# Expert loads issued by ScalarE, and the low part of the expert weights made by GpSimd in one operation

## What was changed

The loads of the experts move from SyncE's program into ScalarE's, each behind the ScalarE operation at which its tiles are known to be free; SyncE keeps the pads and the rows. The pads no longer stand between experts 1 and 2 in one queue. The four VectorE operations of 128x512 a round that made the low part become one GpSimd operation of 128x2048, behind the scatter of rows. ScalarE's copy of the high part moves ahead of `copy_x2T` and `copy_logits`.

```diff
--- before.py
+++ after.py
@@ -416,7 +416,7 @@
 
                 def split_experts(e):
                     if 0 < e <= E:
-                        sp.wait_ge(ew_low, KC * e)
+                        sp.wait_ge(ew_low, e)
                         for n, part in enumerate((high_part, raw_part[(e - 1) % 2])):
                             sp.dma_start(ew_rows[e - 1][:, n * KC * D:(n + 1) * KC * D], part.bitcast(F32)).then_inc(ew_saved, 16)
                     if e + 1 < E:
@@ -456,29 +456,10 @@
                 sp.wait_ge(ew_saved, 32 * E)
                 sp.dma_start(bias, b_exp.rearrange("e d -> (e d)").unsqueeze(0).to_broadcast([P, E * D])
                              .rearrange("p (e d) -> p e d", e=E)).then_inc(gate_loaded, 16)
-
-                def load_expert(e):
-                    sp.dma_start(ew[:, e].rearrange("p s c d -> p (s c d)").bitcast(F32), ew_rows[e]).then_inc(ew_loaded[e // AHEAD], 16)
-
-                sp.wait_ge(kv_ready, B)
-                sp.wait_ge(k_split, 2 * B)
-                sp.wait_ge(q_split, B)
-                load_expert(0)
-                load_expert(1)
                 sp.wait_ge(fill_ready, 2)
                 for e in range(E):
                     row = sp.value_load(fill_at[:, e:e + 1], min_val=0, max_val=SPARE - PADS)
                     sp.dma_start(xg_rows[bass.ds(row, PADS), :], blank_c).then_inc(padded, 16)
-                sp.wait_ge(wo_done, B)
-                sp.wait_ge(pv_done, 2 * B)
-                for e in range(2, 5):
-                    load_expert(e)
-                sp.wait_ge(x1_ready, B)
-                sp.wait_ge(xq_done, B)
-                load_expert(5)
-                sp.wait_ge(stx_done, B)
-                load_expert(6)
-                load_expert(7)
 
                 def load_rows(i):
                     if i >= 3:
@@ -566,6 +547,9 @@
                         for pair in range(2):
                             nc.scalar.activation(xprobs[:, 2 * pair:2 * pair + 2].rearrange("k s j q -> k s (j q)"),
                                                  scores4[:, 2 * pair:2 * pair + 2], ACT.Exp, scale=CROSS_SCALE).then_inc(expx_done, 1)
+                        if d == B - 1:
+                            load_expert(6)
+                            load_expert(7)
                     if live(b):
                         act.wait_ge(kt_done, b + 1)
                         copy(kT[:].rearrange("p a g t -> p (a g t)"), G[2][:, 0:4 * T]).then_inc(kt_read, 1)
@@ -577,19 +561,32 @@
                     if live(b):
                         act.wait_ge(q1t_done, b + 1)
                         copy(qT[:, 1], G[1][:, 0:J * T].rearrange("p (j t) -> p j t", j=J)).then_inc(q1t_read, 1)
-                    if live(e):
-                        copy_x2T(e)
-                        copy_logits(e)
+                        if b == B - 1:
+                            act.wait_ge(kv_ready, B)
+                            act.wait_ge(k_split, 2 * B)
+                            act.wait_ge(q_split, B)
+                            load_expert(0)
+                            load_expert(1)
                     if 0 <= it - SPLIT_FROM < E:
                         act.wait_ge(ew_raw[it % 2], 16 * ((it - SPLIT_FROM) // 2 + 1))
                         act.wait_ge(ew_saved, 32 * (it - SPLIT_FROM))
                         copy(high_part, raw_part[it % 2]).then_inc(ew_high, 1)
+                    if live(e):
+                        copy_x2T(e)
+                        copy_logits(e)
                     if live(b):
                         act.wait_ge(mt_done, b + 1)
                         copy(maxT[:], SC[0][:, 0:J * T]).then_inc(mt_read, 1)
                     if live(c):
                         act.wait_ge(x1t_done, c + 1)
                         copy(x1T_hi[:], G[1][:, 0:KC * T].rearrange("p (c t) -> p c t", c=KC)).then_inc(x1t_high, 1)
+                        if c == B - 1:
+                            act.wait_ge(pv_done, 2 * B)
+                            act.wait_ge(wo_done, B)
+                            act.wait_ge(x1_ready, B)
+                            load_expert(2)
+                            load_expert(3)
+                            load_expert(4)
                         act.wait_ge(xv_done, c + 1)
                         copy(xv[:], G[2][0:T, :].rearrange("t (h d) -> t h d", d=XD)).then_inc(xv_copied, 1)
                     if live(d):
@@ -616,6 +613,8 @@
                     if live(c):
                         act.wait_ge(xq_done, c + 1)
                         copy(xq_tok[:], G[1][0:T, :]).then_inc(xq_copied, 1)
+                        if c == B - 1:
+                            load_expert(5)
                     if live(e):
                         top_gate(e)
                     if live(b):
@@ -624,6 +623,9 @@
                     if live(c):
                         act.wait_ge(xqt_done, c + 1)
                         copy(xqT_hi[:], G[3][:, 0:XC * T].rearrange("p (c t) -> p c t", c=XC)).then_inc(xqt_high, 1)
+
+                def load_expert(e):
+                    nc.scalar.dma_start(ew[:, e].rearrange("p s c d -> p (s c d)").bitcast(F32), ew_rows[e]).then_inc(ew_loaded[e // AHEAD], 16)
 
                 def copy_x2T(e):
                     act.wait_ge(x2t_done, e + 1)
@@ -730,6 +732,10 @@
                                                     k_parts[:, 0, :, dup, :].bitcast(F32), ALU.subtract).then_inc(k_split, 1)
                     if live(e):
                         send_rows(e)
+                    if 0 <= it - SPLIT_FROM < E:
+                        part = raw_part[it % 2]
+                        pool.wait_ge(ew_high, it - SPLIT_FROM + 1)
+                        nc.gpsimd.tensor_tensor(part.bitcast(F32R), part, high_part.bitcast(F32), ALU.subtract).then_inc(ew_low, 1)
                     if live(b):
                         pool.wait_ge(c_high, b + 1)
                         nc.gpsimd.tensor_tensor(cT_lo[:], cT_in[:], cT_hi[:].bitcast(F32), ALU.subtract).then_inc(c_split, 1)
@@ -904,7 +910,6 @@
                     if live(c):
                         dve.wait_ge(x1t_high, c + 1)
                         low_chunks(x1T_lo, G[1], x1T_hi).then_inc(x1t_split, 1)
-                    low_chunk(it, 0)
                     if live(a):
                         dve.wait_ge(k_ready, a + 1)
                         dve.wait_ge(q_ready, a + 1)
@@ -926,11 +931,9 @@
                         dve.wait_ge(fill_done, 1)
                         v.tensor_copy(fill_at, FILLED[0:1]).then_inc(fill_ready, 1)
                         v.tensor_scalar(settled, SETTLED[0:1], 1.0 - BLK, None, ALU.add).then_inc(fill_ready, 1)
-                    low_chunk(it, 1)
                     if live(a):
                         dve.wait_ge(q_high, a + 1)
                         low_part(q_parts[:, :, 1, :], qk[:, 0:D].rearrange("t (h d) -> t h d", d=HD), q_parts[:, :, 0, :]).then_inc(q_split, 1)
-                    low_chunk(it, 2)
                     if it == 0:
                         for n in ("o", "xkv", "xq"):
                             split_weight(n)
@@ -960,7 +963,6 @@
                         dve.wait_ge(pv_done, 2 * a)
                         v.tensor_tensor(v_now, G[0][0:T, KVW:2 * KVW].rearrange("t (g h d) -> t g h d", g=2, d=HD),
                                         bias_qkv[:, QKW:QKVW].rearrange("t (g h d) -> t g h d", g=2, d=HD), ALU.add).then_inc(kv_ready, 1)
-                    low_chunk(it, 3)
 
                 def second_norm(e):
                     if e == 0:
@@ -969,12 +971,6 @@
                     dve.wait_ge(scattered[e % 2], 32 * (e // 2))
                     v.tensor_scalar(x2_rows[e % 2][:, 0:D], summed_y[:], ymoments[:, 0:1], yrstd[:], ALU.subtract, ALU.mult)\
                         .then_inc(x2_ready, 1)
-
-                def low_chunk(it, k):
-                    if 0 <= it - SPLIT_FROM < E:
-                        part = raw_part[it % 2][:, k * D:(k + 1) * D]
-                        dve.wait_ge(ew_high, it - SPLIT_FROM + 1)
-                        v.tensor_tensor(part.bitcast(F32R), part, high_part[:, k * D:(k + 1) * D].bitcast(F32), ALU.subtract).then_inc(ew_low, 1)
 
                 row_of_strip = row_max[:].rearrange("q j (s r) -> q s j r", s=4)
```

## The program it belongs to

```python
x = _layernorm(x + attn(x, ...))                  # 16 x 100 x 512
x = _layernorm(x + xattn(x, ctx_512, ...))
# the experts
logits = jnp.einsum('td,ed->te', xf, gate_w)      # 1600 x 8
top_w, top_i = jax.lax.top_k(logits, 2)
top_w = jax.nn.softmax(top_w)
gates = jnp.zeros((T, 8)).at[jnp.arange(T)[:, None], top_i].set(top_w)
y = jnp.einsum('td,edo->eto', xf, expert_w) + expert_b[:, None, :]   # expert_w: 8 x 512 x 512
x = _layernorm(x + jnp.einsum('te,eto->to', gates, y))
```

## Baseline

| what | value |
|---|---|
| median of 3 executions | 761.27 us (760.11 to 763.78) |
| the profiled execution | 760.48 us |
| its span | 758.7 us |
| PE busy | 616.1 us (81%) |
| DVE busy | 486.3 us (64%) |
| ACT busy | 285.9 us (38%) |
| POOL busy | 264.3 us (35%) |
| chain that ended last | PE 69%, DVE 13%, DMA 5%, ACT 5% |

### One profiled run, no edit

How to read it: one execution, slowest core, us unless ns; L and a number is a source line. 1 busy time by engine, 2 the same in 40 slices (tenths; PEclk the granted TensorE clock), 3 DMA queues, 4 the chain that set the end, 5 groups by cost and what they waited for, 6 DMA issues and landing times.

```text
span 758.7 us, 14836 instructions
## 1 busy us (share of the span) xinstructions
PE 616.1 (81%) x5571; PEld 442.3 (58%) x5571; DVE 486.3 (64%) x909; ACT 285.9 (38%) x535; POOL 264.3 (35%) x331
## 2 busy tenths in 40 slices
PE   1389999999998999989999899989862098999800
PEld 0257577676675766657666576766641076888700
DVE  2565478787777787877878787885551046555436
ACT  3342442543535445254443535423310023333304
POOL 1322132333433333333323433331211056777524
PEclk9667899999999999999999999998965589999955
DMA  8301200203051532525144040082099925555386
GB/s 265 102 21 25 104 24 17 87 25 93 21 185 47 189 122 93 182 59 190 67 147 148 25 146 27 12 306 76 1 322 377 395 94 157 170 170 170 113 310 222
DMA packets 40807, 100.64 MB, mean 133 GB/s; under 512 B 16377, under 2 KB 16762, under 8 KB 37378
## 3 DMA queue, kind: packets, MB, share of 16 engines
q1 hardware_dynamic: 35106, 84.54, 32.3%
q0 software_dynamic: 5632, 15.16, 5.8%
HBM read 64.48 MB, written 43.58 MB: 142 GB/s over the span
## 4 chain that ended last, share of the span: by engine, by line
PE 69%; DVE 13%; DMA 5%; ACT 5%; issue 2%; SPq 0%; POOL 0%; POOLq 0%; ACTq 0%; DVEq 0%
PE banks L238 13%; PE banks L240 13%; PE banks L239 13%; DMA xs<-xg_rows 4%; PE banks L1100 3%; DVE xrow_max L820 3%; PE banks L1126 3%; PE banks L1090 3%; PE banks L1153 3%; PE banks L1142 2%; PE banks L1149 2%; PE banks L1110 2%; ACT w_landing L519 2%; PE banks L1330 2%; PE banks L1196 2%
## 5 line engine op out<-in xcount | busy, mean ns | idle before, releaser
L820 DVE TENSOR_REDUCE row_max<-banks 100x16 fp32r<-100x1600 f32 x32 | 58.3, 1821 | 18.9 <-PE banks L1110 18.9
L238 PE MATMUL banks<-w_qkv_hi,xT_hi 128*100 128x512 f32 (+1 forms) x128 | 45.8, 358 | 16.7 <-ACT route_r L519 16.7
L238 PE MATMUL banks<-ew,xsT_hi 128*128 x128 | 54.0, 422 | 4.5 <-issue 3.7
L729 POOL TENSOR_TENSOR k_parts<-qk,k_parts 100x128 fp32r<-100x128 f32 x32 | 18.8, 608 | 93.8 <-ACT k_parts L519 93.8
L761 POOL TENSOR_TENSOR ys<-xs,w_landing 128x512 f32<-128x512 f32 x32 | 41.4, 1294 | 27.7 <-DMA xs<-xg_rows 26.9
L240 PE MATMUL banks<-ew,xsT_lo 128*128 x128 | 50.9, 398 | 0.0
L239 PE MATMUL banks<-ew,xsT_hi 128*128 x128 | 50.9, 397 | 0.0
L642 ACT ACTIVATE probs<-banks 100x800 f32<-100x800 f32 x64 | 50.1, 839 | 1.7 <-PE banks L1120 1.1
L876 DVE RECIPROCAL recip<-banks 128x400 f32<-128x400 f32 x16 | 42.5, 2659 | 12.1 <-PE banks L1196 12.1
L668 ACT ACTIVATE ys<-ys,gate 128x512 f32<-128x512 f32 x32 | 23.1, 723 | 64.8 <-DVE ys L1068 58.9
L1357 PE MATMUL banks<-ident,xs 128*128 128x128 f32 x128 | 20.0, 283 | 32.5 <-DMA xs<-xg_rows 32.5
(11 more groups left out here) (229 smaller groups left out, 1734.4 us busy)
## 6 DMA issues: line engine op xcount, KB each, us to landing
ew_rows<-w_landing SPq DMA_DIRECT2D x16, 1024.0 KB, 5.3
ew<-ew_rows SPq DMA_DIRECT2D x8, 2048.0 KB, 26.8
xs<-xg_rows SPq DMA_DIRECT2D x32, 264.0 KB
w_landing<-in_w_exp SPq DMA_DIRECT2D x8, 1024.0 KB, 5.4
xg_rows<-in_blank SPq DMA_DIRECT2D x8, 792.0 KB, 10.3
xT_in<-in_xT SPq DMA_DIRECT2D x16, 200.0 KB, 4.9
xin<-in_x SPq DMA_DIRECT2D x16, 200.0 KB
first<-yt_rows SPq DMA_DIRECT2D x12, 256.0 KB, 5.4
```

What stands on the lines that cost most here:

```text
L238: nc.tensor.matmul(out, a_hi, b_hi, start=first, stop=False)
L820: return v.reduce_max(dst, scores4.rearrange("q s (j k) -> q s j k", j=J), AX_X)
```

## Timing with the edit

Faster: a run takes 3.9% less time than it did.

| | before | after |
|---|---|---|
| median | 760.69 us (757.15 to 771.53, 10 executions) | 731.18 us (727.43 to 738.82, 10 executions) |
| ratio | | 0.9607, 95% interval 0.9581 to 0.9634 |
| span of the profiled execution | 758.7 us | 728.2 us |
| PE busy | 616.1 us (81%) | 617.8 us (85%) |
| DVE busy | 486.3 us | 467.7 us |

What follows compares the result with a forecast made beforehand. The prediction took a ring of PE, DVE and ACT to bound the splitting rounds, and rows queued behind pads and loads the experts' start. 761 - 10 (rounds) - 20 (start) + 1 (issuing) = 732 us, range 716 to 750.

Steps and rivals of the forecast that it cites:

- a shorter splitting round: Eight rounds that split an expert's weights: splitting costs about 2.4 us each, 19 us in all, of which 10 come back.
- an earlier start of the experts: Before the expert blocks: earlier loads and rows behind the pads alone let PE start at about 589 instead of 609, 20 us less.
- the 743 us of its gain: Expectation for low part and copy alone: splitting rounds fall to 30.33 us, start of the experts unchanged, about 743 us.
- The ceiling: Splitting rounds: no more than splitting's cost can come back, about 2.4 us a round, 19 us over eight.
- DVE's four pieces: Splitting rounds: DVE makes the low part in four pieces of 683 ns, 2.7 us a round.
- experts 2 to 4 filling a hole of the traffic: Ahead of the pads: loads of experts 2 to 4 start at about 542 us, in a hole of the DMA traffic.
- rows that wait for the pads alone: Start of the experts: first rows queue behind the pads only; before, they came behind pads and six loads, 31.6 us later.
- ScalarE's cost of issuing: ScalarE's program: issuing the expert loads was to cost about 1 us.
- Nothing behind it changes: Behind the start of the experts: no change in time was forecast.

## Looking back

### Why the prediction came out right, and where two of its terms were off

The forecast was 732 us, within 716 to 750; 731.18 us were measured. Its two mechanisms, a shorter splitting round and an earlier start of the experts, are the ones that the runs show. Their terms were mis-sized in opposite directions: the first gave 16.9 us where 10 were forecast, the second 14.0 where 20 were forecast. That the sum came within 1 us is luck.

**The main cause of the outcome.** The kernel went from 760.69 to 731.18 us by two gains that hardly depend on each other. With the low part on GpSimd and ScalarE's copy earlier, eight rounds in which an expert's weights are split became 2.11 us shorter each, 16.9 us. With the experts' loads issued earlier and on a queue of their own, the time from the first norm of the last sequence (15) to the first expert product fell from 68.82 to 54.86 us, 14.0 us. With the low part and the copy alone the kernel took 749.45 us (ratio 0.9818), with the loads alone 747.95 us (0.9852); in each of the two profiles one of the two stretches had moved and the other not (rounds of 30.32 us with 68.08 us to the product; rounds of 32.44 us with 55.95). That the first of the two times is above the 743 us of its gain goes with the clock: two of its four executions ran at a mean granted clock of 0.888 and took 752.64 and 754.43 us, the others at 0.899 and 0.905 and took 746.26 and 743.86 us.

**The splitting rounds: right mechanism, term too small.** The prediction put the cost of splitting at 2.4 us a round, 19 us, and kept 10 of them, because it expected GpSimd's long operation to overrun its idle time by 1.3 us, and ScalarE's earlier copy to wait until the parts of the expert before were stored. What failed is the step from there to a loss of 9 us: both happened, and neither reached PE. GpSimd's operation took 4.55 us and pushed the context split and the norm's small operations to 420.8 and 421.1 us, but 1.77 us of idle time were left ahead of its next work. The copy waited 2.5 to 4.6 us for the store, in the 5.4 us that ScalarE had stood idle before x2T. All of the cost came back: splitting rounds take 30.33 us, as long as full rounds without splitting. The ceiling was also read 2 us too high, as the pair of rounds it was compared with (60.1 us) holds a shorter one, of 29.6 us.

**Which part of the edit it was.** The prediction named DVE's four pieces, 2.7 us a round, as what is taken away. The larger share was ScalarE's copy of 1.91 us, which stood between the logits and maxT, while PE waited for maxT. With that copy alone put back in its old place, the low part still on GpSimd, the splitting rounds took 31.56 us and the kernel 741.83 us: 1.23 of the 2.11 us a round. The rest, 0.88 us, is what the low part on GpSimd gives with the copy in its old place; of the 2.7 us of DVE's pieces only that much was on the path. What the copy gives with the low part left on DVE, and so whether GpSimd is needed at all, was not tried.

**The start of the experts: right mechanism, term too large.** The prediction let the eight pads and the first six experts end near 582 us on the time axis of the kernel before. It then allowed 7 us for GpSimd's two late scatters and the rows, with the first product at 589. The kernel after runs 19.3 us ahead at this place. Its six experts were in at 563.2 us and its pads at 563.8, where GpSimd's first late scatter, which waits for them, starts. That makes 582.5 and 583.1 on the old axis, as forecast. But the product came at 576.06 us, on the old axis 595.3. The step that failed is the one from the pads to the product, 12.2 us instead of 7. The late scatters are not on this path: the first rows were issued at 557.1 us, before the first late scatter at 563.8. What was priced too low is the wait for the rows: they pass experts 6 and 7 in the queue, but not on the DMA engines. The first two blocks (264 KB each) landed 4.8 and 11.0 us behind the pads, at 568.7 and 574.8 us, while experts 6 and 7 were being loaded. With those two experts loaded only after the rows, both blocks were in at most 1.1 us behind the pads, the product came 47.8 us behind the norm instead of 54.9, and the kernel took 724.8 us. That is 21.0 us less to the product than before, the size that was forecast.

The Trainium skill, in "DMA: Bandwidth & Descriptors", section "Queues, rings and completion order", says that every DMA engine takes packets in turn from all the queues that have work for it. The traces agree: beside the two experts on another queue the blocks came 4.8 and 11.0 us behind the pads, and at most 1.1 us without them.

**Own queue or earlier issue.** The prediction counted both, as experts 2 to 4 filling a hole of the traffic and as rows that wait for the pads alone. Each gives most of the gain by itself. With all loads on SyncE's queue but in the early order the product came 58.63 us behind the norm and the kernel took 734.33 us; with the loads on ScalarE's queue but late it was 56.98 us and 734.44 us; with both 54.86 us and 731.18 us. The hole was there: the DMA engines moved nothing in the 9 us ahead of the pads before, and 311 GB/s in the 8 us ahead of them after. Early issue starts the 19 MB of pads and experts some 8 us sooner; the own queue spares the rows the wait for the last 4.2 MB. Together they give 14.0 us instead of 10.2 + 11.8. The likely reason is the rate of the DMA engines, which moved 391 to 440 GB/s from 530 us until the rows were in; no run changed that rate.

**What the prediction left out or priced wrongly around them.** ScalarE's cost of issuing, 1 us, was not to be seen. From the norm of sequence 12 to that of 15, where experts 0 and 1 are issued, it is 88.7 us before and after. The other six are issued behind that norm, and ScalarE's last x2T comes 24.57 us behind it before and 24.58 after. "Nothing behind it changes" missed by 2.7 us, in which the clock has 2.3 (below); the same stretch took 152.3 us where only the low part and the copy were changed, so the loads didn't make it. And 2.3 us were gained ahead of the norm of sequence 4, where the change does nothing. All of it lies ahead of the norm of sequence 0, which comes between 69.7 and 72.8 us in the eight profiles, and no cause was sought.

### What to carry to other kernels

Ask of a long operation not how much busy time it takes from an engine but which wait ends right behind it in that engine's order: a copy of 1.9 us moved a few lines up, into idle time, was worth 1.23 us a round here, and 2.7 us of operations moved to another engine only 0.88. A second DMA queue lets a small transfer pass a large one in the queue, but both still share the engines; issue what is needed first and hold back what isn't. Don't add up the gains of "earlier" and "own queue": here they gave 10.2 and 11.8 us alone and 14.0 together. A sum that comes out right can hold two errors, so check every term against its own stretch of the trace.

### What the runs showed of the hardware

Some blocks into the experts PE stands for 3.75 us, while DVE plans the late blocks. In the kernel before, the clock stayed at full speed behind it; in the kernel after, the same gap was followed by a block at half speed. The stretch behind the gap, with the granted clock (PEclk) in the third column from the right, before:

```profile
632.50:636.00 3.50, 3.49 (x17) 2.94 (x18) 1.64 (x5) 1.21 (x2) 1.46 (x2) 1.00 0.58 142
```

And after:

```profile
599.40:603.00 3.60, 3.58 (x9) 2.81 (x10) 1.23 (x4) 1.20 (x2) 1.55 (x2) 0.50 0.48 110
```

0.50 is the lower of the two levels, 1.2 GHz. From the transpose ahead of the gap to the one behind the block it is 7.21 us before (628.17 to 635.38) and 9.55 us after (595.07 to 604.62), 2.3 us for the same work. The profile with only the low part and the copy changed shows 0.50 there too, and takes 9.61 us. In the five others, with gaps of 3.4 to 4.2 us, the block ran in part at the lower level, and it took 8.4 to 9.2 us; the kernel before is the only one of eight without a fall. So an equal gap had either outcome, why is open, and a few microseconds between two profiles may be nothing else.

The clock also goes with the length of a stretch near the start that no edit touches, from the norm of sequence 0 to that of 1. Where its mean granted clock was 1.00, in three profiles, it took 28.6 to 28.8 us; at 0.89, in four, 30.8 to 30.9 us; at 0.69, in one, 38.35 us. What decides the clock there is open.

ScalarE's issue of an expert load of 2 MB took 0.33 to 0.47 us of its queue's time, and ScalarE's last x2T behind them kept its place to 0.01 us.
